# A transformer layer pair on eight cores: extra TensorE products between the first column groups of GEMM 1

**Profiler page.** How to read it: one execution, slowest core, us unless ns; L and a number is a source line. 1 busy time by engine, 2 the same in 40 slices (tenths; PEclk the granted TensorE clock), 3 DMA queues, 4 the chain that set the end, 5 groups by cost and what they waited for, 6 DMA issues and landing times.

```text
span 982.5 us, 13064 instructions; the slowest of 8 cores (979.8 to 982.5 us)
## 1 busy us (share of the span) xinstructions
PE 908.9 (92%) x4148; PEld 409.7 (42%) x4148; DVE 596.3 (61%) x718; ACT 392.3 (40%) x574; POOL 257.9 (26%) x203
## 2 busy tenths in 40 slices
PE   0456999999999999999999999999999999999893
PEld 0112444444444444444444444444444444444341
DVE  3349964555555555553399795957555575756674
ACT  1113445545544455445340314343433442423654
POOL 0000033333333333332579994200000000000000
PEclk9757999999999999999999999999999999999997
DMA  8999999999999999996562436766556463656278
GB/s 266 341 337 340 338 341 340 342 339 342 342 343 340 339 345 337 339 309 207 183 225 65 137 130 175 250 184 232 171 195 210 140 220 129 224 156 228 88 291 336
DMA packets 54102, 250.44 MB, mean 255 GB/s; under 512 B 7952, under 2 KB 24336, under 8 KB 26896
## 3 DMA queue, kind: packets, MB, share of 16 engines
q1 hardware_dynamic: 44528, 181.43, 54.9%
q10 hardware_dynamic: 9504, 68.16, 21.0%
HBM read 224.40 MB, written 16.78 MB: 245 GB/s over the span
## 4 chain that ended last, share of the span: by engine, by line
PE 86%; DMA 7%; DVE 2%; ACT 2%; issue 2%; SPq 0%; DVEq 0%; ACTq 0%
PE ps L772 44%; PE ps L812 42%; DMA ring<-w 4%; DMA hbuf<-xk 3%; DMA ring<-pk 1%; ACT ring L674 1%; DVE bmr L347 0%; PE ps L795 0%; ACT ring L688 0%; ACT ring L628 0%; ACT ring L643 0%; DVE xbuf L358 0%; DVE xbuf L452 0%; DVE ring L446 0%; DVE ring L491 0%
## 5 line engine op out<-in xcount | busy, mean ns | idle before, releaser
L772 PE MATMUL ps<-xbuf,ring 128*128 128x512 bf16 x2048 | 458.1, 387 | 55.9 <-DVE xbuf L358 24.6
L812 PE MATMUL ps<-ring,hbuf 128*128 128x512 bf16 x2048 | 444.8, 380 | 2.6 <-ACT ring L674 2.6
L772 PEld LDWEIGHTS ps<-xbuf,ring 128*128 128x128 bf16 x2048 | 202.5, 99 | 310.8 <-issue 78.2
L812 PEld LDWEIGHTS ps<-ring,hbuf 128*128 128x128 bf16 x2048 | 200.7, 98 | 245.5 <-issue 6.3
L347 DVE TENSOR_REDUCE bmr<-ring 128x2 f32<-128x2048 int32 x64 | 145.9, 2280 | 159.1 <-DMA ring<-mk 158.8
L643 ACT ACTIVATE ring<-ring,bm 128x512 bf16<-128x512 f32 x248 | 157.5, 709 | 126.6 <-DVE bm L349 52.2
L674 ACT CAST ring<-ring 128x2048 bf16<-128x2048 int32 x64 | 121.4, 1898 | 178.0 <-DVE ring L377 90.5
L377 DVE TENSOR_SCALAR ring<-ring,shs 128x2048 int32<-128x2048 int32 x64 | 89.4, 1428 | 106.2 <-DMA ring<-pk 106.2
L310 POOL TENSOR_TENSOR acc<-acc,hbuf 128x512 f32<-128x512 f32 x64 | 76.6, 1196 | 189.2 <-DVE hbuf L370 189.2
L314 POOL TENSOR_TENSOR acc<-acc 128x512 f32<-128x512 f32 x64 | 82.2, 1284 | 157.8 <-ACT acc L651 156.1
L327 POOL TENSOR_TENSOR acc<-acc 128x512 f32<-128x512 f32 x8 | 17.0, 2128 | 267.0 <-DMA acc<-szb 267.0
(11 more groups left out here) (37 smaller groups left out, 129.4 us busy)
## 6 DMA issues: line engine op xcount, KB each, us to landing
ring<-mk SPq DMA_DIRECT2D x64, 1024.0 KB, 13.3
ring<-pk ACTq DMA_DIRECT2D x64, 1024.0 KB, 7.2
ring<-w SPq DMA_DIRECT2D x62, 1024.0 KB, 13.3
hbuf<-xk SPq DMA_DIRECT2D x8, 2048.0 KB, 25.9
out<-ring SPq DMA_DIRECT2D x14, 1024.0 KB, 4.9
xbuf<-ring SPq DMA_DIRECT2D x256, 32.0 KB, 4.4
acc<-szb SPq DMA_DIRECT2D x8, 768.0 KB, 4.7
ring<-w SPq DMA_DIRECT2D x8, 256.0 KB, 19.9
```

What stands on the lines that cost most here:

```text
L772: i = e.matmul(ps[bank1(v, h)][:, 0:HW], wm_w(v, c), xt(h, c), start=(c == 0), stop=(c == C - 1), skip_group_check=True)
L812: i = e.matmul(ps[BANK2[j]][:, 0:HW], h_tok(h, v, j % 4), slab(v), start=(v == 0), stop=(v == C - 1), skip_group_check=True)
```

**Starting point.**

| what | value |
|---|---|
| three runs | 1097.92, 984.03, 983.96 us |
| profiled execution | 984.09 us |
| its span on the slowest core (core 7) | 982.5 us |
| spans of all cores | 979.8 to 982.5 us |
| mean granted TensorE clock, core 7 | 0.968 |
| mean granted TensorE clock, all cores | 0.968 to 0.989 |
| PE busy | 908.9 us (92%) |
| share of PE in the chain that ended last | 86% |
| share of DMA in that chain | 7% |
| GEMM 1 products (line 772) | 2048, 458.1 us busy, 55.9 us idle before them |

**Computes.**

```python
x = L0_attn_data                                  # [2, 4096, 4096] f32
w1 = weight * elem_mask                           # 4096 x 4096, blocks of 32 x 32; a block counts if its mask is not all 0
x = layernorm(x + einsum('bsk,nk->bsn', x, w1))
w2 = (unpack4(weight_packed) - zero_point) * scale
x = layernorm(x + einsum('bsi,oi->bso', x, w2) + bias)
```

**Change tried.**

`keep_busy(cg, count)` issues `count` products into bank 7 from data of the group that has just arrived; each is a sum started and ended by itself, and nothing reads them. It stands behind the products of each group of tile 0, 22 behind each of the first seven groups and 34 behind the last: 188 products in all, of the same shape as the others.

```diff
+            def keep_busy(cg, count):
+                for t in range(count):
+                    c = 4 * cg + t % 4
+                    e.matmul(ps[7][:, 0:HW], xt(0, c)[:, 0:128], xt(t // 4 % 2, c),
+                             start=True, stop=True, skip_group_check=True)
+
             e.wait_ge(s_cst, 5)
             for cg in range(NCG):
                 e.wait_ge(s_xc, cg + 1)
...
                         for v in range(NV0):
                             for h in range(2):
                                 g1(v, c, h)
+                    keep_busy(cg, 22)
                 else:
                     for v in range(NV0):
                         for h in range(2):
                             for c in range(4 * cg, 4 * cg + 4):
                                 g1(v, c, h)
+                    keep_busy(cg, 34)
             for i in range(2 * NV0, 61):
                 run1(*vh[i])
```

**Estimate beforehand.** The arrival of x was taken to set the pace in tile 0 and TensorE from tile 1 on; 1.8 us saved at tile 1's cold start would carry to the end, giving 982.2 us, range 981.0 to 984.2 us.

**After the run.** The kernel needs nearly the same time, 0.15% more.

| | before | after |
|---|---|---|
| median time | 984.25 us | 985.97 us |
| ratio to before, 95% interval | | 1.0015 [1.0009, 1.0022] |
| profiled execution | 984.09 us | 986.55 us |
| span of its slowest core | 982.5 us (core 7) | 985.0 us (core 1) |
| mean of its eight spans | 981.0 us | 982.5 us |

The kernel became slower, by 1.5 us (0.15%), although the mean clock rose on every core.

The account below looks back on a forecast made before the run.

Parts of the forecast that it names:

- The arithmetic of the fillers: During tile 0: fillers catch up with x by about the fifth group, end near 80.5 us; start of tile 1 stays.
- The size of the prize: Cold start of tile 1: some 9 products at 0.43 us would run at full pace, saving 1.8 us at most.
- the clock outlives a pause of 3.1 us, just: Ahead of tile 1: the clock should survive the 3.1 us pause, since it fell 3.9 us after PE stopped at kernel's end.
- everything behind tile 1 is bound by TensorE and moves up: From tile 1 to the kernel's end: TensorE sets the pace, so all that follows comes 1.8 us earlier.

**Why the prediction was wrong.**

The main cause of the slower time lies at the end of the kernel. In the last step of GEMM 2 TensorE waits for the last unpacked weights; this wait grew by 0.70 us on average, and the clock fell behind it on six cores instead of one, which cost 1.25 us more. With the wait taken away the changed kernel was faster than the unchanged one, 980.61 against 981.35 us.

**The arithmetic of the fillers was right in the main.** It had them catch up with x by the fifth group, end near 80.5 us and leave the start of tile 1 alone. They caught up at the fifth group on two cores and at the sixth to the eighth on the others, which did no harm: on core 1 they ended at 80.58 us, the last 42 products at 0.216 us each. Tile 1 began 0.5 us later than before; but it did so too in a kernel without the early fillers (83.4 us on average) and, less, in a second trace of the unchanged kernel (83.2 us against 82.8), so no cause in the fillers is shown for it.

**The size of the prize was nearly right.** Predicted were 1.8 us for a tile 1 at full clock. Where the clock held, the stretch from tile 1 to GEMM 2 took 430.86 us. Before, it took 432.67 us on core 7, the one that was read, which is 1.81 us more; over all eight cores the difference was 1.5 to 2.9 us, 2.28 us on average.

**The first step that failed: "the clock outlives a pause of 3.1 us, just".** It rested on one fall of the clock on one core, 3.9 us after TensorE's last product. After the pause, 2.7 to 3.0 us long, the clock fell to 0.50 on six of eight cores, and this cost 1.14 us of the 2.28 on average; the stretch took 432.2 to 432.6 us on these six. On four of them it fell before tile 1 had begun, soonest on core 6, where the mean of 0.75 puts the fall at 82.0 us, 2.1 us after the last filler:

```profile
72.42 7.50 PE L821 MATMUL ps<-xbuf 128*128 128x512 bf16 x33
82.66 7.55 PE L772 MATMUL ps<-xbuf,ring 128*128 128x512 bf16 x28 [2.74 <-ACT ring L643]
```

```profile
80.00:84.00 4.00, 1.34 (x4) 0.54 (x5) 4.00 (x2) 4.00 (x7) 0.00 (x0) 0.75 0.99 344
```

The trace of before had the warning on its other cores. By stretches of half a microsecond, the clock fell 2.4, 2.6, 3.0, 3.1, 3.2, 3.5, 3.9 and 4.1 us after the last product of the kernel: on four of eight cores within the 3.1 us of the planned pause. On core 2 TensorE ended at 964.4 us, and the clock fell near 966.8 us, 2.4 us later, by these stretches of core 2 of the kernel before:

```profile
966.00:968.00 2.00, 0.00 (x0) 0.00 (x0) 0.90 (x3) 1.03 (x3) 0.00 (x0) 0.70 1.02 393
968.00:970.00 2.00, 0.00 (x0) 0.00 (x0) 1.01 (x3) 1.05 (x4) 0.00 (x0) 0.50 1.06 369
```

The Trainium skill, page "TensorE: Matmul & The Clock Gate", section "Part 1: The HAM clock gate (the "warmup" mystery)", says that the gate's observation runs freely and is not restarted by a kernel, so the moment of a transition shifts; the traces agree, with falls 2.4 us (core 2) and 3.9 us (core 7) after the last product of one execution. With 12 more fillers, which cut the pause to 0.4 us and less, the clock held on all eight cores and the time was 983.32 us, 0.13% below before.

**The second step that failed: "everything behind tile 1 is bound by TensorE and moves up".** It is the larger one, and the main cause of the loss. The last step of GEMM 2 is not bound by TensorE alone: it waits for the last two casts of the unpacked weights, whose time is set by a load, by VectorE and by ScalarE. The prediction had no term for it. That wait was 1.48 us on average before and 2.18 us after, and behind it the clock fell to 0.50 on six cores instead of one, which made the final sweep 1.25 us longer on average. Together these are 1.95 us, against 0.6 us won up to the start of GEMM 2. With this wait taken away (the last two casts written elsewhere), the changed kernel took 980.61 us and the unchanged one 981.35 us: the loss was gone. The page before had a sign of it: 2.6 us of idle time of GEMM 2's products, ended by a cast. Even with the first step put right, by the 12 more fillers, the kernel took only 0.13% less than before (1.3 us), not 1.8 us.

**The time is that of the slowest of eight cores.** Two cores of the profiled execution kept the clock in tile 1 and started GEMM 2 2.4 us ahead of the others on average. One of them had a span of 977.8 us; the other lost its lead at the last step, with a wait of 2.63 us and a half-clock stretch, and had 982.5 us. The time was 986.55 us all the same. A gain that comes on some cores only counts for nothing.

**What stays open.** The longer wait follows a load that took 6.0 us from issue to unpacking before and 6.7 us after, and again 6.0 us in the kernel that kept only the 34 fillers behind the last group. The early 154 fillers thus seem to go with the late load, but with 12 more fillers behind the last group it took 6.4 us and, without the last wait, 6.2 us. Each of these figures is one execution of eight cores, and no run shows a mechanism. Nor does the length of the wait alone decide whether the clock falls: before, one core kept it through a wait of 2.37 us and another lost it after 1.80 us; with only the last fillers, with waits of 1.5 us on average, four of eight lost it.

**What to carry to other kernels.**

To hold the clock over a wait, fill up to the wait's end and not to a few us before it. 34 products behind the last group of x alone gave 982.94 us, 0.23% below before: the eight products ahead of them ran cold, so they ended 1.4 us or less before the first dense tile. With 154 more behind the earlier groups the same 34 ended 2.7 to 3.0 us before it, and the gain became a loss of 0.15%. Read how long the clock outlives idle time on all cores, since the slowest core sets the time, and stay clear of the shortest: 2.4 us were read before, and 2.1 us came after. No pause of up to 1.4 us ahead of tile 1 cost the clock, on any of the 24 cores of the three traces with no longer one. And before a shift at the start is booked as a shift of the end, look for the waits near the end that do not belong to the bounding engine: here the last step's was worth more (3.1 us of core span on average in the unchanged kernel, with what the clock lost behind it) than the whole cold start (2.28 us).

**What the runs showed of the hardware that was not expected.**

- After pauses of 2.7 to 3.0 us the granted clock fell on four cores before tile 1 had begun and on two 1.3 us after, while TensorE was already busy again. It fell also at the last step, where two waits of 1.3 and 0.8 us with four products between them were enough on one core of the kernel with the last fillers only. On core 1 of the changed kernel, with waits of 2.8 and 0.8 us there, it stayed at 0.50 for about twice as long as in tile 1, 6.8 against 3.4 us.
- All eight cores ran dense products at 0.2155 us each, at a granted clock of 1.00, from 200 to 400 us of every trace read here.
- The record of the clock can miss a fall. In the unchanged kernel without the last step's wait it shows 1.00 through tile 1 on cores 2 and 7, but core 7 did 11 products there in four us, as at half clock, and took 433.74 us from tile 1 to GEMM 2. That the clock held elsewhere rests on the 430.86 us as well.

```profile
84.00:88.00 4.00, 4.00 (x11) 1.48 (x10) 4.00 (x2) 1.47 (x3) 0.00 (x0) 1.00 0.97 342
```

- The additional products of 128x512 during the loading of x left its rate alone: 336 GB/s on core 7 before and on core 1 after, from 24 to 68 us.
